# Key-value sums of a linear attention from the Gram matrix of the normalised rows

### What is the reference?

```python
xn = _layernorm(x, axis=-1)                     # 1250 x 1024
k = (xn @ W_k.T).reshape(B, S, 16, 64)
v = (xn @ W_v.T).reshape(B, S, 16, 64)
kv = jnp.einsum('bshd,bshe->bhde', k, v)        # one 64 x 64 matrix for each head
attn = jnp.einsum('bshd,bhde->bshe', q, kv) * scale
out = attn.reshape(B, S, H * Dk) @ W_o.T
```

### What does the change do?

Only `project_kv` is rewritten; its loops are all written out. No keys and values of tokens are formed any more.

1. All ten tiles of x are loaded at the start and stay in SBUF. They are normalised as before (statistics two tiles ahead) and turned and stored as before. Besides, the unturned rows are split: ACT makes `x_hi`, POOL makes `x_lo` over x itself.
2. The upper triangle of the Gram matrix in eight rows r of blocks, from column 128·r to 1024: rows 0 to 2 while the tiles come (all ten tiles into PSUM banks 2 to 7), rows 3 to 7 afterwards. ACT and DVE split them to `g_hi`, `g_lo`.
3. The lower triangle by 56 transposes of 128 x 128 blocks (`mirror`), 28 of `g_hi` and 28 of `g_lo`, with copies by ACT and DVE.
4. The value weights, loaded during step 1 (pieces of 128 x 1024), are split after the Gram matrix, `v_hi` in the place of `x_hi`.
5. For each block m of 128 columns: T(m) = rows m of G·W_v (`project`, 48 matmuls of 512 columns), split to `t_hi`, `t_lo`; key weights piece m is loaded and split (POOL makes `k_lo`); `products` multiplies the two for eight pairs of heads (24 matmuls of 128 columns) and DVE adds to `kvT`.

```diff
+ROW_PIECES = (((2, 0, 512), (3, 512, 1024)), ((4, 128, 640), (5, 640, 1024)), ((6, 256, 768), (7, 768, 1024)), ((0, 384, 704), (1, 704, 1024)),
+              ((2, 512, 1024),), ((3, 640, 1024),), ((0, 768, 1024),), ((1, 896, 1024),))
+PIECES_TO = (2, 4, 6, 8, 9, 10, 11, 12)
...
+        x_hi, x_lo = sb("p1_x_hi", [T, NT, D], F32R), sb("p1_x_lo", [T, NT, D], F32R)
+        x = at("p1_x", [T, NT, D], F32, x_lo)
...
+        v_raw, v_hi = at("p1_v_raw", [P, C, D], F32, v_lo), at("p1_v_hi", [P, C, D], F32R, x_hi)
...
+            for t in range(NT):
+                sp.dma_start(x[:, t, :], x_dram[t, :, :]).then_inc(x_in[t], 16)
+            for t in range(NT):
...
+                sp.dma_start(scr["xT_hi"][t, :, :], xT_hi[:, b, :].bitcast(F32)).then_inc(xT_out[b], 16)
+                sp.dma_start(scr["xT_lo"][t, :, :], xT_lo[:, b, :].bitcast(F32)).then_inc(xT_out[b], 16)
+                if t >= NT - C:
+                    k = t - NT + C
+                    sp.dma_start(v_raw[:, k, :], wv[k]).then_inc(v_in[k], 16)
+            sp.wait_ge(gram_mm, C)
+            for m in range(C):
+                if m >= 2:
+                    sp.wait_ge(kv_mm, m - 1)
+                sp.dma_start(k_raw[:, m % 2, :], wk[m]).then_inc(k_in[m % 2], 16)
...
+        @block.gpsimd
+        def _(pool):
+            for t in range(NT):
+                pool.wait_ge(x_hi_done, t + 1)
+                pool.wait_ge(xT_mm, 2 * t + 2)
+                nc.gpsimd.tensor_tensor(x_lo[:, t, :], x[:, t, :], x_hi[:, t, :].bitcast(F32), ALU.subtract).then_inc(x_lo_done, 1)
+            for m in range(C):
+                pool.wait_ge(k_hi_done, m + 1)
+                nc.gpsimd.tensor_tensor(k_lo[:, m % 2, :], k_raw[:, m % 2, :], k_hi[:, m % 2, :].bitcast(F32), ALU.subtract).then_inc(k_lo_done, 1)
...  ACT
+            def natural_high(t):
+                act.wait_ge(xn_ready, t + 1)
+                nc.scalar.copy(x_hi[:, t, :], x[:, t, :]).then_inc(x_hi_done, 1)
+            def turned_high(t):
+                if t >= 2:
+                    act.wait_ge(xT_out[t % 2], 32 * (t // 2))
+                for h in range(2):
+                    act.wait_ge(xT_mm, 2 * t + h + 1)
+                    nc.scalar.copy(xT_hi[:, t % 2, half(h)], bank[h][:, :]).then_inc(xT_hi_done, 1)
...
+            root(0)
+            root(1)
+            for t in range(NT):
+                natural_high(t)
+                turned_high(t)
+                if t + 2 < NT:
+                    root(t + 2)
+            for r in range(4):
+                gram_high(r)
...
+            mirror_high(3)
+            for k in range(C):
+                act.wait_ge(v_in[k], 16)
+                nc.scalar.copy(v_hi[:, k, :], v_raw[:, k, :]).then_inc(v_hi_done, 1)
+            for m in range(C):
+                keys_high(m)
+                t_high(m)
+                if m + 4 < C - 1:
+                    mirror_high(m + 4)
...  DVE
+            norm_stats(0, 0)
+            norm_stats(1, 2)
+            base = 4
+            for t in range(NT):
+                norm_finish(t, base)
+                base += 4
+                if t + 2 < NT:
+                    norm_stats(t + 2, base)
+                    base += 2
+                turned_low(t)
...
+            mirror_low(3)
+            for k in range(C):
+                dve.wait_ge(v_hi_done, k + 1)
+                nc.vector.tensor_tensor(v_lo[:, k, :], v_raw[:, k, :], v_hi[:, k, :].bitcast(F32), ALU.subtract).then_inc(v_lo_done, 1)
+            for m in range(C):
+                t_low(m)
+                if m + 4 < C - 1:
+                    mirror_low(m + 4)
+                if m:
+                    add_kv(m - 1)
+            add_kv(C - 1)
...  PE
+            def gram(r, t, done=False):
+                for b, a, z in ROW_PIECES[r]:
+                    i = mm3(pe, bank[b][:, 0:z - a], x_hi[:, t, col(r)], x_lo[:, t, col(r)], x_hi[:, t, a:z], x_lo[:, t, a:z], t == 0, t == NT - 1)
+                if t == NT - 1:
+                    i.then_inc(gram_mm, 1)
...
+            def mirror(m):
+                pe.wait_ge(g_lo_done, PIECES_TO[max(m, 2)])
+                pe.wait_ge(turn_lo_done, m)
+                pe.wait_ge(turn_hi_done, m)
+                for low, (of, done) in enumerate(((g_hi, turn_hi_mm), (g_lo, turn_lo_mm))):
+                    for b, i, j in turned(m, low):
+                        for k in range(i, j):
+                            s = pe.transpose(bank[b][:, col(k - i)], of[:, m, col(m + 1 + k)].bitcast(F32), ident[:, :])
+                    s.then_inc(done, 1)
+            def project(m):
+                pe.wait_ge(turn_hi_done, min(m + 1, C - 1))
+                pe.wait_ge(turn_lo_done, min(m + 1, C - 1))
+                if m >= 2:
+                    pe.wait_ge(t_lo_done, 2 * m - 2)
+                for h in range(2):
+                    for k in range(C):
+                        if m == 0 and h == 0:
+                            pe.wait_ge(v_lo_done, k + 1)
+                        i = mm3(pe, bank[2 * (m % 2) + h][:, :], g_hi[:, k, col(m)], g_lo[:, k, col(m)], v_hi[:, k, half(h)], v_lo[:, k, half(h)], k == 0, k == C - 1)
+                    i.then_inc(t_mm, 1)
+            def products(m):
+                pe.wait_ge(t_lo_done, 2 * m + 2)
+                pe.wait_ge(k_lo_done, m + 1)
+                pe.wait_ge(kv_added, 2 * m + 2)
+                for j in range(C):
+                    i = mm3(pe, bank[6 + j // 4][:, col(j % 4)], t_hi[:, m % 2, col(j)], t_lo[:, m % 2, col(j)], k_hi[:, m % 2, col(j)], k_lo[:, m % 2, col(j)], True, True)
                 i.then_inc(kv_mm, 1)
...
+            turn_x(0)
+            for t in range(NT):
+                if t + 1 < NT:
+                    turn_x(t + 1)
+                pe.wait_ge(x_lo_done, t + 1)
+                for r in range(3):
+                    gram(r, t)
+            pe.wait_ge(xT_lo_done, 2 * NT)
+            gram_row(3)
+            mirror(0)
+            gram_row(4)
+            mirror(1)
+            gram_row(5)
+            mirror(2)
+            pe.wait_ge(g_lo_done, PIECES_TO[3])
+            gram_row(6)
+            gram_row(7)
+            mirror(3)
+            pe.wait_ge(g_lo_done, PIECES_TO[7])
+            for m in range(C):
+                project(m)
+                if m + 4 < C - 1:
+                    mirror(m + 4)
+                if m:
+                    products(m - 1)
+            products(C - 1)
```

More of the change, by code:

```diff
@@ L144, in project_kv @@
[L144 to L154, removed]
@@ new lines, in project_kv, with turned @@
+        kv_mm, kv_added = sem("p1_kv_mm"), sem("p1_kv_added")
+        x_dram = io["x"].rearrange("(t p) d -> t p d", p=T)
+        wk, wv = (io[n].rearrange("(c p) n -> c p n", p=P) for n in ("wkT", "wvT"))
+        col = lambda j: slice(j * P, (j + 1) * P)
+        half = lambda h: slice(h * HALF, (h + 1) * HALF)
+        def turned(m, low):
+            n, first = C - 1 - m, 4 + (2 if m < 3 else 1) * low
+            if n <= 4:
+                return ((first, 0, n),)
+            return ((first, 0, 4), (first + 1, 4, n))
@@ L170, in _ @@
         def _(sp):
[L171 to L180, removed]
@@ L230, in tile @@
[L230 to L244, removed]
@@ L245, in _ @@
-            for b in range(2):
-                tile(NT - 2 + b, b, last=b == 1)
+                act.wait_ge(var_ready, t + 1)
+                nc.scalar.activation(small[:, t, 1:2], small[:, t, 0:1], ACT.Sqrt).then_inc(std_ready, 1)
+            def natural_high(t):
[7 more added lines that the diff above has]
+                    nc.scalar.copy(xT_hi[:, t % 2, half(h)], bank[h][:, :]).then_inc(xT_hi_done, 1)
@@ L248, in _, with take @@
+            for m in range(C):
[3 more added lines that the diff above has]
+                    mirror_high(m + 4)
         @block.vector
         def _(dve):
[L250 to L256, removed]
+            def take(ins, value):
+                ins.then_inc(step, 1)
+                dve.wait_ge(step, value)
@@ L296, in _, with gram_low @@
-            tile(1, 1)
-            with dve.Fori(1, NT // 2 - 1) as i:
-                for b in range(2):
-                    tile(2 * i + b, b)
-            for b in range(2):
-                tile(NT - 2 + b, b, last=b == 1)
-            add_kvT(NT - 1)
+                    nc.vector.tensor_tensor(xT_lo[:, t % 2, half(h)], bank[h][:, :], xT_hi[:, t % 2, half(h)].bitcast(F32), ALU.subtract).then_inc(xT_lo_done, 1)
+            def gram_low(r):
+                for n, (b, a, z) in enumerate(ROW_PIECES[r]):
+                    dve.wait_ge(g_hi_done, PIECES_TO[r] - len(ROW_PIECES[r]) + n + 1)
+                    nc.vector.tensor_tensor(g_lo[:, r, a:z], bank[b][:, 0:z - a], g_hi[:, r, a:z].bitcast(F32), ALU.subtract).then_inc(g_lo_done, 1)
@@ new lines, in gram_row @@
+            def gram_row(r):
+                for t in range(NT):
[9 more added lines that the diff above has]
+                    s.then_inc(done, 1)
```

203 lines of the change are left out of this document (88 added, 115 removed).

### What did one profiled run look like?

The page is one execution under the profiler, slowest core; times in us unless marked ns, Lnnn a source line. Parts: engine busy times, 40 slices in busy tenths (PEclk is TensorE's granted clock), DMA queues, the critical chain, the costliest instruction groups (busy, mean ns, idle before and its releaser), DMA issues. The chain is left out here.

```text
span 1856.3 us, 24503 instructions
## 1 busy us (share of the span) xinstructions
PE 1704.7 (92%) x8009; PEld 1372.4 (74%) x8010; DVE 698.2 (38%) x1362; ACT 409.2 (22%) x746; POOL 239.3 (13%) x460
## 2 busy tenths in 40 slices
PE   7999986999969988999676799999999999999996
PEld 5888874666548867888564578888888888888885
DVE  6333328866632332333351242414142414232421
ACT  4111114111021120000031131414141413132321
POOL 0000002111000000000026012222222212212222
PEclk9999997999989988999888899999999999999998
DMA  6111103222334455555386552536343535353222
GB/s 272 69 45 57 57 26 114 74 74 73 115 133 139 147 191 187 187 186 186 118 283 174 199 182 56 182 65 193 57 147 93 161 98 176 70 146 102 57 51 56
DMA packets 84984, 231.91 MB, mean 125 GB/s; under 512 B 8984, under 2 KB 32280, under 8 KB 84944
## 3 DMA queue, kind: packets, MB, share of 16 engines
q1 hardware_dynamic: 70896, 187.09, 28.4%
q0 software_dynamic: 14048, 44.29, 11.3%
HBM read 163.31 MB, written 70.10 MB: 126 GB/s over the span
## 5 line engine op out<-in xcount | busy, mean ns | idle before, releaser
L1689 DVE TENSOR_TENSOR p_a<-p_sg,p_u 128x512 f32<-128x512 f32 x43 | 29.6, 688 | 341.8 <-PE p_u L115 341.8
L113 PE MATMUL p_y<-p_d_hi,p_aT_lo 128*128 128x512 f32 x384 | 154.1, 401 | 3.3 <-DVE p_aT_lo L1362 1.9
L75 ACT COPY spare<-spare 1x1 f32<-1x1 f32 x145 | 27.4, 189 | 585.8 <-PE p_g L115 163.1
L115 PE MATMUL p_y<-p_d_hi,p_aT_hi 128*128 128x512 f32 x384 | 150.7, 392 | 0.0
L114 PE MATMUL p_y<-p_d_lo,p_aT_hi 128*128 128x512 f32 x384 | 150.5, 392 | 0.0
L113 PE MATMUL p_g<-p_gu_hi,p_xT_lo 128*128 128x512 f32 x344 | 139.7, 406 | 5.4 <-DVE p_gu_lo L1673 4.4
L115 PE MATMUL p_g<-p_gu_hi,p_xT_hi 128*128 128x512 f32 x344 | 135.2, 393 | 0.0
L114 PE MATMUL p_g<-p_gu_lo,p_xT_hi 128*128 128x512 f32 x344 | 135.2, 393 | 0.0
L115 PE MATMUL p_u<-p_gu_hi,p_xT_hi 128*128 128x512 f32 x344 | 134.0, 390 | 0.0
L113 PE MATMUL p_u<-p_gu_hi,p_xT_lo 128*128 128x512 f32 x344 | 133.9, 389 | 0.0
L114 PE MATMUL p_u<-p_gu_lo,p_xT_hi 128*128 128x512 f32 x344 | 133.9, 389 | 0.0
(11 more groups left out here) (272 smaller groups left out, 3352.2 us busy)
## 6 DMA issues: line engine op xcount, KB each, us to landing
gu_raw<-in_gate_up SPq DMA_DIRECT2D x64, 512.0 KB, 5.9
d_raw<-in_down SPq DMA_DIRECT2D x32, 512.0 KB, 6.4
p_x<-in_x SPq DMA_DIRECT2D x20, 512.0 KB, 3.4
p_xT_hi<-xT_hi SPq DMA_DIRECT2D x20, 512.0 KB, 6.3
p_xT_lo<-xT_lo SPq DMA_DIRECT2D x20, 512.0 KB, 5.6
AT_hi<-p_hi SPq DMA_DIRECT2D x10, 640.0 KB, 3.7
p_at_hi<-AT_hi SPq DMA_DIRECT2D x10, 640.0 KB, 4.0
at_hi<-AT_hi SPq DMA_DIRECT2D x10, 640.0 KB, 5.8
```

Of the source, the lines that this page charges most:

```text
L75: return self.nc.scalar.copy(at, zero)
L113: pe.matmul(out, lhs_lo, rhs_hi, start=start, stop=False)
L115: return pe.matmul(out, lhs_hi, rhs_hi, start=False, stop=stop)
L1689: nc.vector.tensor_tensor(a[:, :], sg[:, :], pu[:, :], ALU.mult).then_inc(a_done, 1)
```

### How fast was the old version?

| quantity | value |
|---|---|
| median of 3 runs | 1857.21 us (1855.41 to 1859.01) |
| profiled execution, its time | 1858.07 us |
| profiled execution, its span | 1856.3 us |
| PE busy | 1704.7 us (92% of the span) |
| weight loads busy | 1372.4 us (74%) |
| DVE, ACT, POOL busy | 698.2, 409.2, 239.3 us |
| last addition to `kvT` ends (272.39 + 1.28) | 273.67 us after the start of the span |

### What happened to the run time?

The kernel now needs 3.1% less time.

| | before | after |
|---|---|---|
| median of the runs | 1858.11 us (1855.41 to 1860.01, 4 runs) | 1800.07 us (1797.55 to 1801.2, 4 runs) |
| ratio, 95% interval | | 0.9687 (0.967 to 0.9704) |
| span of the profiled execution | 1856.3 us | 1799.4 us |
| last addition to `kvT` ends | 273.67 us | 218.05 us |
| first load of the next phase | 276.62 us | 222.32 us |

58 us faster, and 4 us under the forecast of 1804. The span is 56.9 us shorter: 55.6 in the changed phase, less 1.3 for a longer gap behind it, 2.2 in the mixing phase, 0.4 in all that follows.

The account below looks back on a forecast made before the run. TensorE was taken as the bound, time being matmul count times pace. The phase would end at 220.2 instead of 273.7 us, 53.5 saved less 0.6 for semaphores: 1805.2 profiled, 1804 median; own range 1798 to 1811, overall 1795 to 1820.

Parts of the forecast that it names:

- tiles and Gram rows 0 to 2 end: Tile stage with Gram rows 0 to 2: about 5.2 us a tile, bounds 4.5 to 6.5, ending at 66.6 us.
- rows 3 to 7, mirrors 0 to 3: Remaining Gram rows and mirrors, PE alone: matmuls 27.7 us plus 44 transposes 4.8, together 32.5 us, to 99.1.
- first half of `project(0)`: Start of the T products, held by value-weight splits on ACT and DVE: ends at 112.0 us, including 0.9 for the clock.
- the rest of the phase: The other T halves, products, transposes and end waits: 108.2 us, to 220.2, with splits and key pieces hidden beside matmuls.
- clearing of 13 more semaphores: Gap after the phase: 13 more semaphores to clear cost 0 to 1.1 us, taken as 0.6.
- the ring: Tile stage: normalise, transpose, cast and split across engines; period about 5.3 us with DVE's stall, 4.7 without, 5.2 taken.
- the lock: Tile stage: DVE operations with two SBUF inputs stand still until POOL's `x_lo` subtraction ends, through an exclusively shared port pair.
- Rival B: Gram rows: narrow matmuls cost as much as those of 512 columns; +10 us, 1814; chance 0.08.
- The stall of the value weights: Before the T products: first piece about 3 us after the last mirror, then seven at DVE's 1.19 us each.
- A: Tile stage: DVE and POOL pace it more slowly, 6 to 6.5 us a tile; +9.6 us, 1814; chance 0.12.
- D: Tiles: PE stays at 1.2 GHz while it waits for others in each tile; +61 us, 1865; chance 0.03.
- C: PE not slowed by its surroundings: tiles at PE's 4.5 us, value-weight stall 5; 7 us less, 1797; chance 0.05.

Follow-up runs that it names:

- the first experiment: The changed kernel run again unaltered: 1801.15 us, ratio 0.9694 to the kernel before; its rival held the shorter following phase a fixed effect of the change.
- four pieces early alone: Changed kernel with four of eight value-weight pieces split during Gram row 4, no other edit: 1796.74 us, ratio 0.968 to the kernel before.
- six beside the other edit: Changed kernel with six value-weight pieces split early, plus DVE's two small two-SBUF-input operations rewritten with one input as scalar operand: 1792.49 us.

### Why was the prediction right?

The forecast named the mechanism and hit the time to 4 us; its chosen range of 1798 to 1811 holds the result. By its own steps, in us:

| step | forecast | measured | off |
|---|---|---|---|
| tiles and Gram rows 0 to 2 end | 66.6 | 65.39 | -1.2 |
| rows 3 to 7, mirrors 0 to 3 | 32.5 | 32.7 | +0.2 |
| first half of `project(0)` | 12.9 | 11.2 | -1.7 |
| the rest of the phase | 108.2 | 108.7 | +0.5 |
| clearing of 13 more semaphores | +0.6 | +1.3 | +0.7 |
| later phases | 0 | -2.6 | -2.6 |

The sum of the last column is -4.1; the span was to be 1856.3 - 52.9 = 1803.4 and was 1799.4. Most of the 4 us are no merit or fault of the model: 2.6 came in later phases, where nothing was forecast. Inside the phase two terms were 2.9 too high and two 0.7 too low.

*What bounds.* PE was to be in front everywhere but in the tiles and at the value weights, at 85% in the tiles. It was busy 38.63 of 40 us there, 97%: the stall made the ring longer than PE's work by 0.3 us, not 0.7. I had PE's own need at 4.5 and it is 4.62. And I let both small DVE operations stand until POOL was done and then put 1.55 us behind; only the first stood, the second (line 298) came when POOL had finished, and 1.3 us lay behind. The place and the cause, the lock, were right, and taking the stall away gave 0.33 us a tile and 2.2 us in the phase.

*Widths.* 0.173, 0.147, 0.120 forecast, 0.177, 0.147, 0.120 measured; the run with full rows priced them together. Rival B, all widths at one price, would have made full rows 21.6 us dearer, not 37 to 38.

*The stall of the value weights.* Three terms were each a little high: the first piece after 2.56 us (forecast 3.0), the pieces 1.12 apart by PE's starts (100.66 to 108.51 for seven; forecast 1.19), and 0.9 for the clock. The clock did fall to 0.50, from 102.1 to 105.5. Three matmuls at 1.2 GHz take 1.28 us, a little more than one subtraction (9.17/8 = 1.15), so PE fell some 0.3 us behind DVE. It had caught up by 106.3 and waited for the last two pieces again, so the fall was free. The last piece took 0.81 rather than 0.7. That makes -0.44 - 0.48 - 0.9 + 0.1 = -1.7.

*The rest.* 0.5 more than said: the wait before `products(7)` (1.5, forecast 1.4) was named, but not that the clock would fall behind it. It fell at 214.7, and the last 8 matmuls of 24 took 0.213 each, not 0.111. Against that no other wait appeared between 112 and 212 us.

*Semaphores.* The bound (0 to 1.1) was too low. It had taken the whole gap of 2.95 as an upper price for 34 of them, 0.087 each; the gap grew by 0.10 for each of the 13 and by 0.071 for each of 30 more. The gap as a whole can't be read as a price per semaphore.

*Later phases.* Taken as 0 within 3 us; -2.6 came. The mixing phase was 257.9 us long before and 255.7 after. In its first 50 us the clock differs, in the rest it doesn't. Before, then after:

```profile
276.62:326.62 50.00, 31.67 (x104) 22.64 (x104) 40.00 (x72) 20.97 (x30) 11.47 (x7) 0.77 0.33 113
326.62:534.50 207.88, 189.26 (x921) 118.91 (x921) 127.78 (x360) 29.25 (x55) 15.20 (x6) 0.96 0.26 86
```

```profile
222.32:272.32 50.00, 29.74 (x105) 21.00 (x106) 41.40 (x75) 20.86 (x30) 12.18 (x7) 0.81 0.36 120
272.32:480.20 207.88, 187.95 (x921) 118.55 (x920) 128.38 (x359) 31.50 (x57) 15.03 (x6) 0.96 0.25 86
```

All eleven traces of changed kernels have 255.2 to 256.8 us here, all below the 257.9 of before. That is what the rival of the first experiment asked for, a fixed effect of the change. The two variants of the kernel before point both ways: 257.6 with nearly no splits, 256.4 with two of three matmuls. So neither chance nor an effect of the change is excluded, and what sets the 2.2 us stays open.

*The rivals.* A (6 to 6.5 us a tile) and D (clock low in the tiles) did not come: 4.95 us and 1.00. The ring of A is real, though: with the subtraction on DVE it was at 5.65. By the time alone C (1797) is as near to 1800 as the forecast (1804), and only the rows separate them. C had no delay of PE in the tiles: there was one of 0.33 us a tile, and it went away with DVE's stall. C had a stall of 5 us at the value weights, the forecast 7.4 with the clock; it was 11.2 less 24 matmuls at 0.2267, 5.8. The cause in the tiles is the forecast's, the sizes lie between the two; that the time lands inside the forecast's range and not C's is partly luck. One argument against D does not hold: PE without gaps does not always have 1.00. The earlier trace rows has 4.00 of 4 us busy at 0.50, and from 102.1 to 105.5 us after PE was busy throughout at 0.50.

### What carries over to other kernels?

Where TensorE is the bound, count columns, not matmuls (down to the 128 columns measured here): forming a symmetric product as a triangle and turning the rest cost 37 us less than forming it in full. When work on PE shrinks, look for what it had covered: a DVE operation on 128 numbers that stands still beside a POOL subtraction, a weight split that is queued behind the last copy, the semaphores of the phase. Look at the last wait of a phase as well: here 1.5 us of it came with another 0.6 to 2.4 at the lower clock, and using two idle banks took both away.

### What did the runs show of the hardware that was not expected?

- A gain early in a phase can be lost at its end. The clock fell around the 1.5 us wait before `products(7)`: within that group in the kernel after (214.7), ahead of it with four pieces early alone and with six beside the other edit (the group's starts then span 4.9 us, not 2.6). It also fell ahead of it in two slower kernels, with full rows and with `x_lo` on DVE, so the place does not follow from the gain. Without the wait it did not fall, and after a wait of 1.4 us in the kernel before it did not fall either.
- A fall of the clock cost nothing where another engine set the pace: 102.1 to 105.5 us after, and in the first tile of the kernel before with two of three matmuls.
- Each of 30 further semaphores of a phase cost 0.07 us of serial time between two phases.
